# A graph-attention and mixture-of-experts chain without the TensorE products that have no use

### What does this kernel compute?

```python
x = x + L0_gnn(layernorm(x), adj)     # G0: e = leaky_relu(s1[:,None]+s2[None,:]); softmax over neighbours; elu(att @ h)
x = x + L0_ffn(layernorm(x))          # F0: 8 experts, top 2, relu
x = x + L1_gnn(layernorm(x), adj)     # G1a, G1b, G1c: three attention layers in a row, no normalisation between
x = x + L1_ffn(layernorm(x))          # F1: 6 experts, top 2, two hidden layers
x = x + L2_gnn(layernorm(x), adj)     # G2: score of the own node only, so a plain mean over neighbours; then a layer norm
x = x + L2_ffn(layernorm(x))          # F2: one linear layer
x = x + L3_gnn(layernorm(x), adj)     # G3: as G0
x = x + L3_ffn(layernorm(x))          # F3: 16 experts, top 2, silu
```

### What does the change do?

All calls of `keep_clock`, the function itself and its four constants are left out: 24 products ahead of the first transpose of F0, G1a, F1, G2 and F3, with the wait between their two halves; 4 in each head of G1a, G1b, G1c and G3; and 24 in three groups between G2 and G3, with one wait. That is 160 products.

```diff
-HEAD_KEEP = 4
-KEEP_A, KEEP_B = 12, 12
-KEEP_L2 = 8
...
-            def keep_clock(n, bank):
-
-                for _ in range(n):
-                    pe.matmul(ps[:, bank, :], ident_h[:], maskT[:, 0, 0:BANK], start=True, stop=True)
-
...
             def normed_rows(name, use=lambda c: None):
-                if name != "G0":
-                    keep_clock(KEEP_A, MISC)
-                    pe.wait_ge(var_made, scales_at(name, 0))
-                    keep_clock(KEEP_B, MISC)
...
                 if g:
                     turn_f2_top(a)
-                    keep_clock(HEAD_KEEP, 0)
                     spread_bases(a)
...
             linear(0)
-            keep_clock(KEEP_L2, MISC)
-            pe.wait_ge(var_made, scales_at("in G2", 1))
-            keep_clock(KEEP_L2, MISC)
             turn_part("G3", 0)
             linear(1)
             values(5)(0)
-            keep_clock(KEEP_L2, MISC)
             turn_part("G3", 1)
             values(5)(1)
             attention(5)
```

### What does the profiler show before the change?

The page is one execution under the profiler, slowest core; times in us unless marked ns, Lnnn a source line. Parts: engine busy times, 40 slices in busy tenths (PEclk is TensorE's granted clock), DMA queues, the critical chain, the costliest instruction groups (busy, mean ns, idle before and its releaser), DMA issues.

```text
span 570.7 us, 9902 instructions
## 1 busy us (share of the span) xinstructions
PE 474.9 (83%) x3459; PEld 391.2 (69%) x3471; DVE 325.7 (57%) x982; ACT 180.3 (32%) x450; POOL 149.5 (26%) x243
## 2 busy tenths in 40 slices
PE   0989979999999989899799988877998358687760
PEld 0759858999869979899377768856896235454440
DVE  3799457334459568396764275672866934333323
ACT  2640163453251150421546621022313113222222
POOL 5072130110030000000300032243003067777770
PEclk9999989999999999999989999976999569989995
DMA  7651001011000000000001000192002000111004
GB/s 297 273 113 17 2 0 28 21 37 28 15 16 2 1 1 0 1 1 2 1 14 30 16 0 2 33 341 70 1 1 101 2 26 24 38 38 49 23 13 150
DMA packets 22689, 26.08 MB, mean 46 GB/s; under 512 B 5194, under 2 KB 18194, under 8 KB 22644
## 3 DMA queue, kind: packets, MB, share of 16 engines
q1 hardware_dynamic: 19124, 21.19, 11.3%
q0 software_dynamic: 3232, 4.09, 3.0%
q10 hardware_dynamic: 288, 0.20, 0.1%
HBM read 22.86 MB, written 4.56 MB: 48 GB/s over the span
## 4 chain that ended last, share of the span: by engine, by line
PE 56%; DVE 18%; issue 7%; ACT 7%; POOL 6%; DMA 5%; SPq 0%; POOLq 0%; DVEq 0%; ACTq 0%
PE ps L774 19%; PE ps L892 8%; DMA prob<-x_rows,prob 3%; PE ps L975 3%; DVE stats L1317 3%; POOL y_rows L615 2%; PE ps L874 2%; PE ps L848 2%; PE ps L850 2%; PE ps L849 2%; PE ps L812 2%; PE ps L736 2%; PE ps L657 1%; POOL rstd L568 1%; DVE prob L1401 1%
## 5 line engine op out<-in xcount | busy, mean ns | idle before, releaser
L774 PE MATMUL ps<-wh_rest,prob 128*128 128x129 f32 x880 | 104.3, 276 | 0.7
L774 PEld LDWEIGHTS ps<-wh_rest,prob 128*128 128x128 f32 x880 | 100.9, 192 | 2.7 <-ACT wh_rest L1165 1.3
L1494 DVE SCALAR_TENSOR_TENSOR x<-ps,disp,x 128x128 f32<-128x128 f32 (+1 forms) x154 | 42.4, 343 | 54.3 <-PE ps L892 54.2
L566 POOL TENSOR_SCALAR var_eps<-moments 128x4 f32<-128x4 f32 (+3 forms) x24 | 5.0, 210 | 254.8 <-DVE moments L1320 254.7
L1209 ACT ACTIVATE w_in<-ps,w_exp 128x512 f32<-128x512 f32 (+1 forms) x84 | 49.5, 635 | 44.6 <-PE ps L850 38.5
L1410 DVE SCALAR_TENSOR_TENSOR prob<-ps,factors,maskT 128x1408 f32<-128x1408 f32 x35 | 56.6, 1676 | 0.0
L892 PE MATMUL ps<-w_exp,w_in 128*128 128x128 f32 (+1 forms) x484 | 56.4, 275 | 0.0
L892 PEld LDWEIGHTS ps<-w_exp,w_in 128*128 128x128 f32 (+1 forms) x484 | 54.8, 188 | 0.3
L1171 ACT ACTIVATE hp_exp<-hp 128x384 f32<-128x384 f32 (+1 forms) x20 | 9.9, 496 | 134.4 <-DVE hp L1420 134.4
L1128 ACT ACTIVATE xn<-x,shift,rstd 128x128 f32<-128x128 f32 x52 | 22.0, 482 | 75.6 <-POOL shift L569 75.5
L610 POOL DMA_INDIRECT prob<-x_rows,prob x37 | 37.9, 1025 | 29.9 <-DVE prob L1611 18.9
(11 more groups left out here) (247 smaller groups left out, 845.5 us busy)
## 6 DMA issues: line engine op xcount, KB each, us to landing
w_in<-in_L_ffn_w SPq DMA_DIRECT2D x2, 2048.0 KB, 12.0
prob<-in_adj SPq DMA_DIRECT2D x4, 677.0 KB, 10.0
w_exp<-in_L_ffn_W SPq DMA_DIRECT2D x16, 128.0 KB, 2.1
spare<-in_adj SPq DMA_DIRECT2D x2, 677.0 KB, 13.1
w_exp<-in_L_ffn_expert_w SPq DMA_DIRECT2D x18, 64.0 KB, 1.9
x_rows<-xn SPq DMA_DIRECT2D x4, 256.0 KB, 2.3
w_in<-in_adj SPq DMA_DIRECT2D x1, 677.0 KB, 14.5
hp<-in_adj SPq DMA_DIRECT2D x1, 677.0 KB, 15.4
```

The source lines that it names most:

```text
L774: m = pe.matmul(ps[:, bank, (t - t0) * AW:(t - t0 + 1) * AW], prob[j % PROBS_AHEAD][:, cols(t)], wh_scaled[:, j, :], start=first and t == ...
L1494: ins = dve.scalar_tensor_tensor(x[0:r, t, :], tile_out(t, r), disp[0:r, t, bass.ds(e, 1)], x[0:r, t, :], ALU.mult, ALU.add)
```

### How long did it take before?

| | |
|---|---|
| time, median of 3 runs (lowest, highest) | 577.72 us (573.02, 579.24) |
| the profiled execution: its time, its span | 572.45 us, 570.7 us |
| mean granted TensorE clock | 0.944 of full speed |
| TensorE matmul busy | 474.9 us (83%) |
| VectorE busy | 325.7 us (57%) |
| ScalarE busy | 180.3 us (32%) |
| GpSimd busy | 149.5 us (26%) |
| products of L657, the ones without a use | 34.5 us, 150 of 160 recorded |
| chain of waits: TensorE, VectorE, idle without a seen cause, ScalarE, GpSimd, DMA | 56%, 18%, 7%, 7%, 6%, 5% |

### Did it help?

The edit cost 1.8% of the run time.

The changed kernel took 585.11 us (median of 4 runs, 583.21 to 585.42) against 576.16 us (median of 4, 573.02 to 579.24): 1.0178 of before, 95% interval 1.013 to 1.0226, or 9 us more. The profiled execution spans 583.3 us, 12.6 us more than the one of before. That is more than the difference of the medians, because the profiled execution of before (572.45 us) was one of its short ones.

The account below looks back on a forecast made before the run. Behind each normalisation TensorE waits for VectorE, ScalarE and GpSimd; in attention and expert products TensorE sets the pace. Losses of 10.1 us less 0.6 give 9.5 us more: 587 us, 8 times in 10 between 578.5 and 597.

Parts of the forecast that it names:

- The products occupy waiting time: Whole kernel: nearly all of the 160 products' 34.5 us is time in which TensorE would have waited anyway.
- At G1a 0.6 us come back: G1a: a block of products on the path ends at 164.08, first xn chunk ready about 161.5; 0.6 us credited for shorter queueing.
- 0.8 us are lost to slowed transposes and values: G1a: transposes and values slowed without the products, 0.8 us lost.
- One more fall, 1.7 us each: G1a, F1, G2 and G3: idle gaps of 5 to 6 us bring one more clock fall each, 6.8 us in all.
- 0.5 us at F3: F3: 0.5 us lost, as the path there is mostly VectorE's.
- 1 us more at F0: F0: 1 us more lost, where a fall of the clock already happens.
- 1 us from the two inner heads: The two inner heads: 1 us lost, where a fall of the clock is uncertain.
- The other way: If real work alone holds the clock, only G1a's freed queue is left: 577 us; any result within 1% got 0.31.

### Why was the prediction right?

The forecast was 587 us, with 578.5 to 597 as its range; the kernel without the products took 585.11 us. The main cause of the 9 us: without the products TensorE is idle in gaps of 3 to 7 us at the normalisations, the granted clock falls from 2.4 to 1.2 GHz, and the useful products behind the gap run at half clock on the path. The mean clock fell from 0.944 to 0.891. It is shown by three results. With the products at the normalisations alone put back, the kernel took 1.006 of before (1.0014 to 1.0106) instead of 1.0178 (1.013 to 1.0226). With all 160 products in place but 16 columns wide instead of 512, it took 1.0173 (1.0078 to 1.0269). And at F3 the same 33 products took 4.06 us at a clock of 0.97 and 7.09 us at 0.50, while the other engines took the same time, which lengthened the whole stretch from 13.57 to 15.64 us.

The Trainium skill, "TensorE: Matmul & The Clock Gate", Part 1, says that the slow clock is the default and that activity releases it. The trace agrees: 0.50 at 447.8 behind the empty gap, 0.97 in the same place where the gap was filled.

Point by point. The lengths are those of one traced execution of each kernel: before, changed, and five further kernels in which part of the products was put back, made narrow or left out alone.

- *The products occupy waiting time, so leaving them out gains almost nothing.* Right. 34.5 us of product time went, and no stretch up to F3's routing became shorter.
- *At G1a 0.6 us come back, as a block of products there stood on the path; 0.8 us are lost to slowed transposes and values, and 1.7 to a fall of the clock.* In sum 1.9 us forecast, 1.4 measured. The first transposes did start earlier, 4.5 instead of 6.8 us after the first statistics. But the clock was 0.51 from 166.2 to 173.1, and the last values ended 12.8 instead of 11.4 us after. What the queue gave back, the clock took. In three other kernels without wide products at G1a they ended after 12.0 to 12.2 us, but in one that has them after 12.0 too, behind a fall at 156.5 in F0's last expert. So the cost at G1a is not apart from that of falls that one trace shows and another does not at a place where the kernels are alike. G1a was also not the only place where a block stood on the path: at G2 the transposes started 4.5 instead of 4.8 us after the first statistics.
- *One more fall, 1.7 us each, at G1a, F1, G2 and between G2 and G3.* The sum was nearly right, 6.8 forecast and 7.1 measured (1.4 + 1.6 + 0.9 + 3.2), but not evenly. At G2 a low clock of 10.3 us cost only 0.9 us, because TensorE had waited 1.9 us for VectorE's casts behind it, and now waits 0.4 us. Between G2 and G3 TensorE stood at 0.50 for 13.7 and again 10.2 us, which cost 3.2 us; that part took 68.1 to 70.1 us in the three kernels that have its 24 products, and 70.9 to 72.2 in the four that have not. At F1 the 1.6 us lie ahead of the routing. There the growth was 0.2 and 0.4 us in the two other kernels with F1's products, and 1.0 to 3.5 us in the three others without them.
- *0.5 us at F3, since VectorE mostly sets the path.* Mis-sized: 2.07 us, the same within 0.01 us in all four kernels without wide products at F3, and nothing in the two others with them. Between the last normalised chunk and the routing there are only TensorE's transposes and gate products and one copy of 0.49 us on ScalarE. The rest of F3 took no longer (127.9 against 128.5 us), but that says nothing of what a low clock costs there: from the routing on it stayed at 0.50 for 25 us in the changed kernel (455.4 to 480) and for 24 us in the one before (442.3 to 466).
- *1 us more at F0.* 3.5 us in the profiled execution, but little of it from the products ahead of F0. The low clock at F0 itself (74.1 to 84.3) cost 0.5 us up to the routing, as a fall stood there before too, and in the three other kernels without these products that part was not longer than before at all. The rest came with two falls further on, behind thin products, that is, of few partitions or few columns: one at 156.0, which four of the five other kernels also show (153.9 to 156.5), and one at 87.7, which none of them shows. In those five F0 to G1a grew by only 0.3 to 0.8 us. So about 2.7 of the 3.5 us stand in the trace of the changed kernel alone.
- *1 us from the two inner heads, uncertain.* 0 in the trace of the changed kernel, where both kept 1.00. With the heads' products alone left out one of the two fell, and G1a to F1 was 0.9 us longer. In two other kernels without them both fell, and it was 2.4 and 2.6 us longer. With just those 16 products out the kernel took 1.0021 (0.9993 to 1.0048), so this term is small.
- *The other way, that the real work alone holds the clock as at G2, and 577 us.* It did not come so. Without its products G2 stood at 0.50 for 10.3 us; in the kernel before, the sparse work there had followed products without a use that lasted from 334.1 to 339.2.

So the sum of 9.5 us met the measured 9 us partly by luck. F0, F3 and the part between G2 and G3 were taken too low, and G1a, G2 and the heads too high. And the growths of the stretches, in which the terms were measured, add up to 12.6 us and not to 9, because the traced execution of before is 3.7 us under its median. Why one trace has such a fall and another has not stays open, and so do the shares of G1a, F0 and the heads. The kernels with only the heads' or only the 24 products between G2 and G3 put back took 1.0103 and 1.0125, with intervals of 0.9% to either side.

### What carries over to other kernels?

Work that nothing reads can still be paid work: before leaving out TensorE products that sit in a gap, ask what the granted clock does behind the gap, and who sets the path there. The price is the useful TensorE time that would run at 0.50 and lies on the path (here 1 to 3 us behind gaps of 3 to 7 us); where another engine ends later anyway, it is less (at G2 0.9 us for 10.3 us of low clock). In this kernel products of 16 columns did nothing where products of 512 held the clock; no width between was tried.

### What was not expected of the hardware?

The clock also falls where the page shows TensorE busy throughout, behind thin products. In the changed kernel the timeline before two such falls shows 22 products of 8 columns, then 22 products on 8 partitions:

```profile
85.51 2.66 PE L812 MATMUL ps<-gate_w,inT 128*128 128x8 f32 x22
...
153.36 2.72 PE L916 MATMUL ps<-bias_out,spare 8*128 8x128 f32 x22
```

Behind the second the clock was 0.50 from 156.0 (shown above), behind the first 0.51 over 3.50 us of unbroken work:

```profile
87.70:91.20 3.50, 3.50 (x11) 2.92 (x12) 2.89 (x35) 0.92 (x2) 0.00 (x0) 0.51 0.12 33
```

The profiled execution of before has neither fall, though the same products are there. Nor did the two inner heads behave alike in the execution without their products: one kept 1.00, the other fell to 0.55. A single trace therefore shows one draw of these falls, and what brings one on was not tested. Thirteen runs of the kernel before spread over 571.8 to 580.1 us, and the four shortest have the highest clocks (0.941 to 0.947). The Trainium skill, "TensorE: Matmul & The Clock Gate", Part 1, says that the clock gate's watch does not restart with the kernel, and that the point at which the clock changes differs from run to run for that reason. The spread here fits this; no run shows it, as each kernel was traced once.
